# Gated cross-attention and mixture block: setup reordered, gate softmax per four tiles, normalisations on POOL, first mixture products among the last attention tiles

**Profile.** How to read it: one execution, slowest core, us unless ns; L and a number is a source line. 1 busy time by engine, 2 the same in 40 slices (tenths; PEclk the granted TensorE clock), 3 DMA queues, 4 the chain that set the end, 5 groups by cost and what they waited for, 6 DMA issues and landing times.

```text
span 540.6 us, 13075 instructions
## 1 busy us (share of the span) xinstructions
PE 467.7 (87%) x5063; PEld 383.0 (71%) x5063; DVE 437.5 (81%) x787; ACT 374.0 (69%) x657; POOL 202.2 (37%) x210
## 2 busy tenths in 40 slices
PE   3346668899999999999998866889999999999994
PEld 2234547788888888888877655668888888888882
DVE  1627899999999999999988774187888988988997
ACT  3446547688888888888887664387776776777772
POOL 2403447576666767667676343120000000000000
PEclk9999989999999999999999999699999999999997
DMA  6920000000000000000000000034100330160040
GB/s 199 327 53 16 1 16 2 16 16 17 7 14 16 17 16 4 18 17 16 2 3 1 4 1 1 1 87 132 39 2 0 99 78 0 33 141 0 0 78 19
DMA packets 20990, 20.41 MB, mean 38 GB/s; under 512 B 6485, under 2 KB 14354, under 8 KB 20930
## 3 DMA queue, kind: packets, MB, share of 16 engines
q1 hardware_dynamic: 20090, 19.28, 13.5%
q0 software_dynamic: 128, 0.20, 0.2%
q10 hardware_dynamic: 720, 0.20, 0.2%
HBM read 18.56 MB, written 1.11 MB: 36 GB/s over the span
## 4 chain that ended last, share of the span: by engine, by line
PE 71%; DVE 12%; ACT 8%; SPq 3%; DMA 2%; issue 2%; POOL 1%; DVEq 0%; ACTq 0%
PE ps_t L829 11%; PE ps_q L817 8%; PE ps_q L819 8%; PE ps_q L818 8%; PE ps_t L817 4%; PE ps_y L860 4%; PE ps_t L819 4%; PE ps_t L818 4%; PE ps_s L925 3%; PE ps_s L945 3%; PE ps_s L818 3%; PE ps_s L819 3%; PE ps_s L817 3%; ACT a_kT L469 3%; PE ps_s L876 2%; DMA x_in<-in_x_dram 2%
## 5 line engine op out<-in xcount | busy, mean ns | idle before, releaser
L759 DVE TENSOR_TENSOR hid_lo<-hid,hid_hi 128x512 fp32r<-128x512 f32 x128 | 90.0, 706 | 19.9 <-ACT hid_hi L540 17.5
L532 ACT ACTIVATE hid<-ps_s,cols 128x512 f32<-128x512 f32 x64 | 44.0, 690 | 23.4 <-PE ps_s L819 21.1
L532 ACT ACTIVATE hid<-ps_t,cols 128x512 f32<-128x512 f32 x64 | 44.1, 689 | 21.6 <-PE ps_t L819 21.6
L399 POOL TENSOR_TENSOR y_v<-y_mv,eps 128x4 f32<-128x4 f32 x3 | 0.6, 202 | 145.8 <-DVE y_mv L729 145.8
L817 PE MATMUL ps_q<-hid_hi,w_hi 128*128 128x512 f32 x128 | 50.9, 398 | 0.4 <-DVE hid_lo L759 0.3
L818 PE MATMUL ps_q<-hid_lo,w_hi 128*128 128x512 f32 x128 | 50.7, 396 | 0.0
L819 PE MATMUL ps_q<-hid_hi,w_lo 128*128 128x512 f32 x128 | 50.4, 393 | 0.0
L365 POOL TENSOR_TENSOR b_sh<-b_sh,b_rs 128x1024 f32<-128x1024 f32 x16 | 30.5, 1904 | 48.5 <-DVE b_rs L615 48.5
L382 POOL TENSOR_TENSOR b_sh<-b_sh,b_mx 128x1024 f32<-128x1024 f32 x16 | 30.5, 1905 | 41.6 <-DVE b_mx L669 41.6
L540 ACT CAST hid_hi<-hid 128x512 fp32r<-128x512 f32 x64 | 39.8, 621 | 5.7 <-ACT hid L532 0.4
L829 PE MATMUL ps_t<-cst,a_qk 128*128 128x128 f32 x256 | 34.5, 279 | 6.1 <-DVE a_qk L623 6.1
(11 more groups left out here) (182 smaller groups left out, 1377.1 us busy)
## 6 DMA issues: line engine op xcount, KB each, us to landing
gate_rows<-gates_dram SPq DMA_DIRECT2D x32, 256.0 KB, 6.3
w_whole<-in_L_ffn_w_dram SPq DMA_DIRECT2D x1, 2048.0 KB, 9.5
x_in<-in_x_dram SPq DMA_DIRECT2D x16, 64.0 KB, 1.8
m_in<-in_mask_BxSxS_if_dram SPq DMA_DIRECT2D x32, 32.0 KB, 2.1
c_in<-in_ctx_dram SPq DMA_DIRECT2D x15, 64.0 KB, 1.9
out_dram<-y_all SPq DMA_DIRECT2D x3, 256.0 KB, 2.4
wqkv_whole<-in_L_ffn_Wq_dram SPq DMA_DIRECT2D x1, 512.0 KB, 3.7
wqkv_whole<-in_L_ffn_Wk_dram SPq DMA_DIRECT2D x1, 512.0 KB, 4.5
```

The lines of the kernel that those rows point to most:

```text
L532: act.activation(hid[:, k % RING, :], hid_bank(k), ACT.Gelu_apprx_tanh, bias=cols[:, ROW_B1 + k:ROW_B1 + k + 1]).then_inc(hid_done, 1)
L759: dve.tensor_tensor(hid_lo[:, k % RING, :], hid[:, k % RING, :], hid_hi[:, k % RING, :].bitcast(F32), ALU.subtract).then_inc(lo_done, 1)
```

**Old kernel.**

- median of 3 runs: 542.33 us (542.27 to 546.72)
- profiled execution: 542.38 us, span 540.6 us, granted clock 0.981
- TensorE (PE) busy: 467.7 us, 87%
- VectorE (DVE) busy: 437.5 us, 81%
- ScalarE (ACT) busy: 374.0 us, 69%
- GpSimd (POOL) busy: 202.2 us, 37%
- chain that ended last: PE 71%, DVE 12%, ACT 8%, SP queue 3%, DMA 2%

**Reference program.**

```python
def xattn(q_in, kv, mask):          # 16 heads of 8; q, k, v = in @ W.T + b
    s = where(mask == 0, -1e9, q @ k.T / sqrt(8))
    return softmax(s) @ v @ Wo.T + bo
def ffn(x):
    h = layernorm(x) * ln_g + ln_b
    q, k, v = h @ Wq, h @ Wk, h @ Wv            # 16 heads of 64
    q, k = l2norm(q) * q_scale, l2norm(k) * k_scale
    a = softmax(where(causal, 10 * q @ k.T, -1e9)) @ v
    h = layernorm(a @ Wo) * ln_g + ln_b
    gate = softmax(h @ gate_w + gate_b)         # 8 experts
    hid = gelu(h @ w1[e] + b1[e])               # 128 -> 512, every expert
    moe = sum_e gate[e] * (hid @ w2[e] + b2[e]) # 512 -> 128
    return layernorm(moe) * ln_g + ln_b
x = x + tanh(g_xattn) * xattn(layernorm(x), ctx, mask)
x = x + tanh(g_ffn) * ffn(layernorm(x))
```

**Modification.**

- Setup: loads in another order; w1, w2 and the three projections' weights arrive under semaphores of their own (quarters of w1 and w2) and are rounded by quarters on ScalarE. The quarters of w1 and w2 are subtracted on POOL, at tiles' steps 6 to 24 and after, not on VectorE at steps 3 to 5.
- x_n and a_n, the normalised x of the two layer norms, are made on POOL.
- The gate's logits of four tiles are gathered, and one softmax is taken over them; the gates are transposed once per four tiles, not in the first group of the mixture. The last softmax and the last tile's inverse deviation are powers on POOL.
- Eight first products and four second ones of the mixture's group 0 stand among the steps t = 19 to 24, a fifth second product behind them, with their gelus and splits. The first chunks' sums go to ps_q and ps_x.
- Nearly all steps of all engines have another place in `body(t)`, and some another lag.

```diff
@@ sync
-            sp.dma_start(cst[:, :], consts).then_inc(xw_in, 16)
             sp.dma_start(x_in[:, 0, :], x_t[0:P]).then_inc(x_ins[0], 16)
+            sp.dma_start(cst[:, :], consts).then_inc(cst_in, 16)
...
-            sp.dma_start(w1_whole[:, :, :].rearrange("p (e c) f -> p e (c f)", e=E),
-                         w1.rearrange("e d f -> d e f")).then_inc(w1_in, 16)
+            for j in range(4):
+                two = slice(2 * j, 2 * j + 2)
+                sp.dma_start(w1_whole[:, quarter(j), :].rearrange("p (e c) f -> p e (c f)", e=2),
+                             w1[two].rearrange("e d f -> d e f")).then_inc(w1_in[j], 16)
@@ gpsimd
+            def low(lo, whole, hi, part, high_made, count, made):
+                pool.wait_ge(high_made, count)
+                pool.tensor_tensor(lo[:, part, :], whole[:, part, :], hi[:, part, :].bitcast(F32), ALU.subtract).then_inc(made, 1)
...
+                if t == 6:
+                    low(w2_lo, w2_whole, w2_hi, quarter(0), w2_high, 1, w2_low)
+                if t == 14:
+                    low(w1_lo, w1_whole, w1_hi, quarter(0), w1_high, 1, w1_low)
...
+                if has(t, 2):
+                    done(pool, "x_rstd", n[2])
+                    pool.tensor_scalar(x_n[:, :], x_in[:, at[2], :], x_mv[:, 0:1], x_ln[:, 1:2], ALU.subtract,
+                                      ALU.mult).then_inc(s["x_normed"], 1)
...
+                if has(t, 4):
+                    done(pool, "a_rstd", n[4])
+                    pool.tensor_scalar(a_n[:, :], x1_all[:, bass.ts(t - 4, D)], a_mv[:, 0:1], a_ln[:, 1:2], ALU.subtract,
+                                      ALU.mult).then_inc(s["a_normed"], 1)
+                if ends(t, 9):
+                    group_done(pool, "g_sum_inv", n[9])
+                    pool.tensor_tensor(gates[:, (t - 9) // PER, :, :], b_ge[:, :, :], b_gr[:, :].unsqueeze(1).to_broadcast([P, E, PER]),
+                                       ALU.mult).then_inc(s["g_done"], 1)
@@ vector
-                if t == 3:
-                    low(w1_lo, w1_whole, w1_hi, slice(0, H), w1_high, 1, w1_low)
-                if t == 4:
-                    low(w1_lo, w1_whole, w1_hi, slice(H, NK), w1_high, 2, w1_low)
-                    low(w2_lo, w2_whole, w2_hi, slice(0, H), w2_high, 1, w2_low)
-                if t == 5:
-                    low(w2_lo, w2_whole, w2_hi, slice(H, NK), w2_high, 2, w2_low)
@@ tensor
-                if t == TILES + 5:
-                    pe.wait_ge(w1_low, 2)
-                    hidden(0, 0)
-                    hidden(0, 1)
...
+                if has(t, 5):
+                    done(pe, "q_copied", n[4])
+                    done(pe, "b_probs", n[5])
+                    transposes(lambda c: b_pn[:, 2 * c:2 * c + 2, :].rearrange("p b k -> p (b k)")).then_inc(s["b_probs_turned"], 1)
...
+                if has(t, 4):
+                    done(pe, "b_probs_copied", n[5])
+                    done(pe, "k_normed", n[4])
+                    transposes(lambda c: a_qk[:, 1, 2 * c:2 * c + 2, :].rearrange("p h d -> p (h d)")).then_inc(s["k_turned"], 1)
+                if t == 21:
+                    second(0, 0, True)
...
+                if t == 19:
+                    hidden(0, 0)
...
-                if has(t, 5):
-                    done(pe, "k_copied", n[4])
-                    done(pe, "b_probs", n[5])
-                    transposes(lambda c: b_pn[:, 2 * c:2 * c + 2, :].rearrange("p b k -> p (b k)")).then_inc(s["b_probs_turned"], 1)
...
+                if t == 23:
+                    hidden(0, 7)
             for t in range(TILES + LAGS - 1):
                 body(t)
+            second(0, 4, True)
...
-            pe.wait_ge(w2_low, 2)
             experts(0, True)
+            done(pe, "h_low", TILES)
+            group_done(pe, "g_copied", TILES)
```

More of the change, by code:

```diff
@@ L1 @@
+import math
 from contextlib import ExitStack
@@ L241, in done, with group_done @@
                 eng.wait_ge(s[product], min(value, TILES))
+        def group_done(eng, product, value):
+            if value >= PER:
+                eng.wait_ge(s[product], min(value, TILES) // PER)
         def landed(eng, sems, tile, each=1):
@@ L247, in places, with ends, quarter, hid_bank @@
         def places(t):
-            return {k: t + 1 - k for k in range(8)}, [(t + k) % 2 for k in range(LAGS)]
+            return {k: t + 1 - k for k in range(10)}, [(t + k) % 2 for k in range(LAGS)]
         def has(t, k):
             return 0 <= t - k < TILES
-        def hid_bank(k):
+        def ends(t, k):
+            return has(t, k) and (t - k) % PER == PER - 1
+        def quarter(j):
+            return slice(j * (NK // 4), (j + 1) * (NK // 4))
+        def hid_bank(g, k):
+            if isinstance(g, int) and g == 0 and k < RING:
+                return (ps_q[:, 1, :], ps_x[:, :])[k % 2]
             return (ps_s if k % 4 < 2 else ps_t)[:, k % 2, :]
@@ L317, in store @@
                              .rearrange("p (t d) -> p t d", d=D)).then_inc(stored, 16)
+            for g in range(GROUPS - 1):
+                send(g)
+            sp.wait_ge(s["v_projected"], TILES)
+            sp.wait_ge(s["k_turned"], TILES)
+            sp.wait_ge(s["x1_made"], TILES)
+            sp.wait_ge(gT_out, 16 * (GROUPS - 1))
             for e in range(E):
-                gate_row(0, e, True)
-            with sp.Fori(1, GROUPS) as g:
+                gate_row(0, e)
+            send(GROUPS - 1)
+            sp.wait_ge(gT_out, 16 * GROUPS)
+            for g in range(1, GROUPS):
                 for e in range(E):
-                    gate_row(g, e, False)
+                    gate_row(g, e)
                     if e == E // 2:
@@ L358, in body @@
[L358 to L362, removed]
-                if has(t, 5):
-                    done(pool, "b_sum_inv", n[5])
+                                       ALU.mult)
+                if t == 3:
+                    pool.wait_ge(bias_made, 2)
+                if has(t, 3):
+                    landed(pool, x_ins, t - 3)
+                    pool.tensor_tensor(x_keep[:, at[3], :], x_in[:, at[3], :], tg_bo[:, :], ALU.add).then_inc(s["x_biased"], 1)
@@ L428, in high, with round_act, gelu @@
                 act.copy(hi[:, part, :], whole[:, part, :]).then_inc(made, 1)
+            def round_act(g, k):
+                if isinstance(g, int) and g == 0:
+                    ge(act, hid_used, k + 1 - RING)
+                else:
+                    act.wait_ge(hid_used, g * NK + (k + 1 - RING))
+                ge(act, hid_done, g * NK + (k + 1))
+                act.copy(hid_hi[:, k % RING, :], hid[:, k % RING, :]).then_inc(hi_act, 1)
+            def gelu(g, k):
+                ge(act, hid_ps, g * NK + (k + 1))
+                if isinstance(g, int) and g == 0:
+                    ge(act, lo_done, k + 1 - RING)
+                else:
+                    act.wait_ge(lo_done, g * NK + (k + 1 - RING))
+                act.activation(hid[:, k % RING, :], hid_bank(g, k), ACT.Gelu_apprx_tanh,
+                               bias=cols[:, ROW_B1 + k:ROW_B1 + k + 1]).then_inc(hid_done, 1)
@@ L441, in body @@
+                if t == 22:
+                    gelu(0, 4)
                 if has(t, 3):
@@ L445, in body @@
                     act.activation(a_ln[:, 1:2], a_ln[:, 0:1], ACT.Exp, scale=-0.5).then_inc(s["a_rstd"], 1)
-                if has(t, 4):
-                    done(act, "k_sumsq", n[4])
-                    act.activation(a_lnss[:, 1, :], a_ss[:, 1, :], ACT.Ln, bias=eps2[:, 2:3]).then_inc(s["k_log"], 1)
-                    done(act, "k_log", n[4])
-                    act.activation(a_r[:, 1, :], a_lnss[:, 1, :], ACT.Exp, scale=-0.5).then_inc(s["k_rnorm"], 1)
-                    done(act, "q_turned", n[4])
-                    act.copy(flat(a_qT), flat(ps_t)).then_inc(s["q_copied"], 1)
-                if has(t, 6):
+                if t == 3:
+                    high(w1_hi, w1_whole, quarter(0), w1_in[0], w1_high)
+                if t == 21:
+                    gelu(0, 2)
+                    gelu(0, 3)
+                if has(t, 6) and t < TILES + 5:
                     done(act, "b_moments", n[6])
@@ L466, in body @@
                                    bias=cols[:, ROW_B:ROW_B + 1]).then_inc(s["a_scaled"], 1)
+                if has(t, 1):
+                    act.copy(xnT[:, :], ps_x[:, 0:P]).then_inc(s["xn_copied"], 1)
                 if has(t, 4):
@@ L499, in body @@
                     act.activation(a_sq[:, :, :].rearrange("p h d -> p (h d)"), flat(ps_q), ACT.Square).then_inc(s["q_squared"], 1)
+                if ends(t, 7) and t < TILES + 6:
+                    group_done(act, "g_shifted", n[7])
+                    act.activation(flat(b_ge), flat(b_ge), ACT.Exp).then_inc(s["g_exped"], 1)
+                if ends(t, 8):
+                    group_done(act, "g_turned", n[8])
+                    act.copy(gT[:, (t - 8) // PER, :], ps_y[0:E * PER, 0:P]).then_inc(s["g_copied"], 1)
                 if has(t, 2):
```

(194 more changed lines are left out.)

642 lines of the change are left out of this document (327 added, 315 removed).

**Effect.** Change in run time: +3.8%.

| | before | after |
|---|---|---|
| median | 542.3 us | 562.8 us |
| profiled execution, span | 542.38 us, 540.6 us | 562.71 us, 560.9 us |
| ratio to before, 95% interval | | 1.038 (1.036 to 1.041) |

A forecast was written before the change was run, and what follows sets the result against it. The prediction took VectorE's subtractions to bound the start, TensorE the steady tiles, with TensorE partly idle at the hand-over: 542.3 - 9.9 - 6 - 11.5 = 515 us, between 500 and 530.

The forecast's parts named there:

- 9.9 us at the start: First hundred microseconds: VectorE's weight subtractions (2.20, 5.32, 2.37 us) bound the chain; moving w1's and w2's to POOL gains 9.9 us.
- 6 us in the steady tiles: Steady attention tiles: less stands behind the key eviction, so 0.5 us per tile is gained over about twelve tiles.
- 11.5 us at the hand-over: Hand-over to the mixture: eleven more products fit TensorE's idle 11.9 us (7.5 us); not awaiting the last tile gains 4 us.
- the two evictions: Steady tiles: TensorE, the limit, stands once per tile behind two ScalarE evictions, 0.46 and 0.91 us.
- the way to 547 us: Slower case: POOL delays sixteen tiles by 2 us, inserted products the last tile; 32 us lost; slower by over 1%: 0.04.
- Nothing at the hand-over runs against the products: Hand-over: the forecast fitted eleven products into TensorE's idle 11.9 us and counted no POOL weight subtractions there.

**Why the prediction was wrong.**

The prediction was 515 us, from three gains: 9.9 us at the start, 6 us in the steady tiles, 11.5 us at the hand-over. The kernel takes 562.8 us, 20.5 us more than before.

**The main cause is a ring through all engines, closed by the order of two ScalarE steps.** A ring is a chain of waits that comes back to its own start one tile later, so that its length is the least period of a tile. In the changed kernel the exponential of the self-attention's softmax stands behind the eviction of the value projection in ScalarE's program; before, it stood ahead of it. A chain from one value eviction to the next then contains the exponential, its sum and reciprocal on VectorE, the product on POOL, TensorE's transposes and cross-attention scores, the mask and maximum, the subtraction on POOL, the second exponential, and TensorE's transposes, weighted sums and value projection. It takes 18.67 us, and as it returns to the next tile's eviction it is the period of a tile: 18.68 us on average over the twelve steady tiles, in place of 17.06. With this pair alone swapped back the kernel took 541.6 us: 21.2 us less, as much as the whole loss, and the period of a tile fell to 17.28 us.

Step by step:

- *TensorE stays the limit of the steady tiles and gets 0.5 us per tile back.* This step failed, and it made the result. I looked at which engine had least idle time before, and asked what was taken from it; I did not ask whether the new orders close a longer chain. All that this needs could be had beforehand, as the instructions take about as long in the kernel before (the exponential 1.06 us in both, the eviction 1.02, the sum 1.21 and 1.22, each of POOL's two steps 1.90): the ring's steps add up to about 18.2 us, the 18.67 us less the passing from engine to engine. That is more than the 17.06 us of a tile, so a program order that closes this ring must make the tiles longer, and the order of the two steps can be read from the two programs (the eviction's lag went from 5 to 4 and it was put ahead of the exponential). Nor did the 0.5 us come once the ring was opened. The prediction took the two evictions, 1.37 us on the chain of waits, for time in which TensorE stands; it stood for 0.45 us of it in a tile. With the pair swapped back this wait is gone, but TensorE is busy for 16.83 us of a tile in place of 16.51, and most tiles take 17.06 us, as before. Why its work takes longer there is not shown.
- *POOL, with the normalisations and the subtractions, may hold up every tile by 2 us.* I named this, with a chance of 0.04 for a slower kernel, as the way to 547 us. The direction came, the mechanism hardly: with both normalisations back on VectorE the kernel took 562.8 us, no difference. They take longer on POOL (0.80 us each, against 0.47 and 0.54 on VectorE before), off the ring. The subtractions do hold up a step, but by about 0.6 us in three tiles, and only once the ring is open.
- *The start gains the 9.9 us of VectorE's subtractions.* The mechanism fits, the size was too large. Taken at the start of a tile's causal mask, the changed kernel was 3.2 us ahead by tile 2, and 6.7 us with the ring opened, so the ring took half of it back. From the first tile's mask to that of tile 2 the kernel with the ring open takes 33.5 us in place of 41.7, 8.2 us less, and 7.69 of the 9.9 us of subtractions lay there. The first tile's mask itself came no earlier (64.41 us against 63.54), though the other 2.20 us lay ahead of it. There the chain of the changed kernel goes through POOL, which makes the normalisation and takes 2.81 us for a subtraction that takes 1.90 otherwise; with both normalisations back on VectorE the mask came at 62.61 us.
- *The hand-over gains 11.5 us, as eleven more products fit into idle time and the gate softmax is off the path.* From tile 14's mask to the end the kernel lost 4.0 us (234.6 us in place of 230.6). The last gates' exponentials are a power on POOL, which takes 5.43 us for 128x32, and TensorE, which must transpose these gates before its next product, waits 4.79 us. With a product in place of the power (its exponential left out) the kernel took 557.7 us, 5.1 us less. I could have seen the price: before, a power of 128x4 took 1.02 us.
- *Nothing at the hand-over runs against the products.* I left out the weight subtractions that the change puts at the end of POOL's program. There are three in a row there, 7.94 us, and the two steps by which VectorE splits a gelu's result, and which fall among them, take 2.79 and 2.59 us, where their means over the run are 0.71 and 0.47 us. With the swapped pair the kernel took 541.6 us, and 536.4 us when the last four subtractions were moved into POOL's idle time as well; without the power too, the two steps took 0.69 and 0.42 us. TensorE also pays twice for these waits: it stood for 4.79, 1.79 and 2.08 us within 15 us, and behind the first and the last of them its matmuls came 0.43 us apart, where 0.23 us is usual; the granted clock from 380 to 384 us was 0.50, the lower of the two levels (1.2 of 2.4 GHz).

With the ring open, the subtractions early and the power left out the kernel took 529.6 us, 13 us less than before. In its profile 8.0 of the predicted 9.9 us at the start have come, a loss of 2.3 us in the steady tiles in place of a gain of 6, and 6.4 of the 11.5 us at the hand-over. So the sum was too high in all three terms, and the ring, the power and the late subtractions took more than what there was of it.

The Trainium skill, page "SBUF — State Buffer", section "Who interferes with whom", says that POOL and VectorE share a pair of ports, which the one that issues first keeps for its whole instruction while the other is blocked; on VectorE it names casts in a two-port mode, and operations with two inputs in SBUF against a POOL instruction that reads SBUF. The trace agrees in size: the subtraction with its two inputs took 2.79 us and the cast 2.59 us, each about as long as one of POOL's three subtractions (7.94 / 3 = 2.65 us). Whether this cast runs in a two-port mode no run here shows. The Trainium skill, page "GPSIMD Engine Reference", section "Elementwise — side-by-side cycle accounting", gives 1.96 as the ratio of POOL's time to VectorE's for the sum of two tensors. The trace comes near it for the subtractions: on POOL those of 128x1024 that stand alone took 2.36 to 2.41 us, on VectorE before those of 128x2048 took 2.55 us in the mean, a ratio of about 1.9 per element.

**What to carry to other kernels.**

When a change reorders the programs of several engines, look for the chain that returns to its own start one tile later: follow the program orders and the waits once round, add the durations from the trace of the kernel before, and compare the sum with the period of a tile. If it is longer, it sets the period, however idle every engine is, and one swapped pair of steps can open or close it; put a step whose input is ready ahead of one that waits. Cost every operation that moves to another engine by a row of that operation on that engine (a power is not a product), and look at what another engine does at that time: here three subtractions on POOL made two of VectorE's steps take 2.79 and 2.59 us in place of 0.71 and 0.47.

**What the runs showed of the hardware.**

- A power on POOL is dear: 5.43 us for 128x32, 1.01 us for 128x4 and 0.58 us for 128x1, where a product of 128x32 takes 0.24 us.
- POOL and VectorE slow each other. During three subtractions of 128x1024 on POOL (2.65 us each in place of 2.36 to 2.41), a subtraction of 128x512 on VectorE took 2.79 us in place of 0.69 and a cast of 128x512 took 2.59 us in place of 0.42. In the setup, while VectorE made a subtraction of 1.22 us, one of POOL's took 2.81 us in place of 1.90.
- ScalarE's wait of 1.97 us per tile, on an engine busy for 66% of the span, marked the place of 21 us; the busy shares do not show it.
